# The run-up of a 32-head attention stage, written anew: one batch's queries at a time, sums in quarters, halves on ScalarE and VectorE

### What is the reference?

```python
x = x + _L0_xattn_ref(_layernorm(x, axis=-1), ctx_2048, L0_xattn_Wq, L0_xattn_Wk, L0_xattn_Wv)
x = x + _L0_ffn_ref(_layernorm(x, axis=-1), ...)
...                        # three more attention and three more feed-forward blocks

def _L0_xattn_ref(x, context, Wq, Wk, Wv):   # x: b x 100 x 256, context: b x 1444 x 256
    q = x @ Wq.T
    k_raw = context @ Wk.T
    v_raw = context @ Wv.T
    # 32 heads of 8; k and v are interleaved in one 512 wide row
    q = _rmsnorm(q)        # t * rsqrt(mean(t * t) + 1e-6), per head
    k = _rmsnorm(k)
    scores = einsum('bhnd,bhmd->bhnm', q, k) * 8 ** -0.5
    return einsum('bhnm,bhmd->bhnd', softmax(scores), v)   # heads put side by side
```

### Which lines change?

- Queries: only batch 0's are normalised, split, turned and spread into `qbd` ahead of the steps; batch 1's norm is taken in steps 0 to 1, its halves in steps 3 to 5, it is turned in step 10 and spread by GpSimd in step 11.
- Sums of squares: ahead of the steps only those of the weights and of batch 0's context; batch 1's in four quarters, in steps 1 to 4, its scale in steps 6 and 7.
- Halves: the high halves move from GpSimd to ScalarE, and each piece is done in two parts, one a step (with VectorE's low half), in steps 3 to 18. `WHOLE` goes from 6 to 8.
- Memory: `vs` has 9 columns a head instead of 32, so its two large memsets go; VectorE clears two PSUM banks instead, and GpSimd clears `qbd` a batch at a time.
- Loads: the weights come ahead of the context, and batch 0's context in two parts.
- `keep_warm` matmuls are fewer in the run-up, but 11 instead of 2 at its start, which now wait only for the f32 identity.

```diff
-WARM_START = 2
+WARM_START = 11
-WHOLE = 6
+WHOLE = 8
-SPLITS = [(0, 1), (0, 2), (1, 0), (1, 1), (1, 2), (0, 0)]
-SPLIT_STEPS = [3, 4, 6, 9, 12, 15]
+SPLITS = [(0, 2), (1, 0), (1, 1), (1, 2), (0, 0), (0, 1)]
+QUARTER_STEPS = [1, 2, 3, 4]
+SCALE_STEP = 6
+TURN_STEP = 10
+PLACES_STEP = 11
+WEIGHTS_STEPS = [3, 4]
+SPLIT_STEPS = [[5, 6], [8, 9], [11, 12], [13, 14], [15, 16], [17, 18]]
...
 # Setup.pool
-        gpsimd.memset(vs[:, VS // 2:], 0.0).then_inc(cleared, 1)
-        gpsimd.memset(self.qbd[:].bitcast(F32), 0.0).then_inc(cleared, 1)
-        pool.wait_ge(cleared, 3)
         gpsimd.memset(vs[:, :, :, HD0:HD0 + 1], 1.0).then_inc(cleared, 1)
+        self.clear(0)
 # Setup.dve
-        vector.memset(self.vs[:, 0:VS // 2], 0.0).then_inc(self.cleared, 1)
+        for bank in self.sums_banks:
+            vector.memset(self.k.psum[:, bank, 0:4 * S], 0.0).then_inc(self.flushed, 1)
 # Setup.pe
-        pe.wait_ge(self.ident_ready, 2)
+        pe.wait_ge(self.ident_ready, 1)
...
 # ContextParts
-    def high(self, pool, n):
-        b, p = SPLITS[n]
-        src, hi, _ = self.piece(b, p)
-        self.k.nc.gpsimd.tensor_scalar(hi, src, self.up[:, b:b + 1], None, ALU.mult).then_inc(self.high_ready, 1)
+    def high(self, act, n, w):
+        b, src, hi, _ = self.piece(n, w)
+        act.wait_ge(self.scales_ready, b + 1)
+        self.k.nc.scalar.activation(hi, src, ACT.Copy, scale=self.up[:, b:b + 1]).then_inc(self.high_ready, 1)
...
 # Queries
+    def pool_places(self, pool):
+        pool.wait_ge(self.turned_ready, 1)
+        for h in range(4):
+            self.k.nc.gpsimd.tensor_copy(self.place(1, h), self.turned1[32 * h:32 * h + 32]).then_inc(self.placed, 1)
+            pool.wait_ge(self.placed, h + 1)
+        pool.sem_inc(self.qbd_ready, 1)
...
 # run_pe
-                pe.wait_ge(queries.qbd_ready, 2 * B)
-                pe.wait_ge(parts.roots_ready, 1)
+                pe.wait_ge(queries.qbd_ready, 2 + b)
...
-                        k.psum[32 * h:32 * h + 32, PV + g // 4, (g % 4) * S:(g % 4 + 1) * S],
+                        k.psum[32 * h:32 * h + HD0 + 1, PV + g // 4, (g % 4) * S:(g % 4 + 1) * S],
...
-        queries.pe_project(pe, ln.xt_ready)
+        queries.pe_project(pe, ln.xt_ready, start.flushed)
         project(0)
-        keep_warm(k, KT, 8)
-        queries.pe_turn(pe)
-        keep_warm(k, KT, 7)
+        queries.pe_turn(pe, 0)
+        keep_warm(k, KT, 1)
...
 # run_act, ahead of the steps
-        queries.act_norms(act)
+        queries.act_square(act, 0)
+        queries.act_norm(act, 0)
+        queries.act_square(act, 1)
+        act.wait_ge(wkv_in, 16)
+        parts.squares(act, 1, Wkv[:], wide_scratch[:, 0:4 * D].rearrange("p (w n) -> p w n", w=DC))
+        queries.act_places(act)
+        norm(0)
+        queries.act_norm(act, 1)
+        act.wait_ge(ctx_in[0], 16)
+        act.wait_ge(ctx_in[1], 16)
+        parts.squares(act, 0, ctxT[:, 0], wide_scratch[:, 0:DC * M].rearrange("p (w m) -> p w m", w=DC))
+        parts.scale_act(act, 0, SCALES)
...
 # heads32
-    vs = sb("vs", [P, VS, H0, 32])
+    vs = sb("vs", [P, VS, H0, HD0 + 1])
+        sp.dma_start(Wkv[:], WkvT_dram.rearrange("(c p) n -> p c n", p=P)).then_inc(wkv_in, 16)
+        for n, (b, at) in enumerate(((0, slice(0, MOFF[PIECE])), (0, slice(MOFF[PIECE], M)), (1, slice(0, M)))):
+            sp.dma_start(ctxT[:, b, :, at], ctxT_dram[b].rearrange("(c p) m -> p c m", p=P)[:, :, at]).then_inc(ctx_in[n], 16)
```

More of the change, by code:

```diff
@@ L164, with __init__ @@
 class Setup:
-    def __init__(self, k, x_dram, prefetch, vs, qbd, cleared):
+    def __init__(self, k, x_dram, prefetch, vs, qbd, cleared, sums_banks):
         self.k, self.x_dram, self.prefetch, self.vs, self.qbd, self.cleared = k, x_dram, prefetch, vs, qbd, cleared
-        self.x_in, self.ident_cleared, self.ident_ready, self.eps_ready = (k.sem(n) for n in ("x_in", "id0", "id", "eps"))
+        self.sums_banks = sums_banks
+        self.x_in, self.ident_cleared, self.ident_ready, self.eps_ready, self.flushed = (
+            k.sem(n) for n in ("x_in", "id0", "id", "eps", "flushed"))
     def sp(self, sp):
@@ L180, in pool, with clear @@
                              base=0, pattern=[[-1, P]], channel_multiplier=1).then_inc(self.ident_ready, 1)
-        gpsimd.memset(vs[:, VS // 2:], 0.0).then_inc(cleared, 1)
-        gpsimd.memset(self.qbd[:].bitcast(F32), 0.0).then_inc(cleared, 1)
-        pool.wait_ge(cleared, 3)
         gpsimd.memset(vs[:, :, :, HD0:HD0 + 1], 1.0).then_inc(cleared, 1)
+        self.clear(0)
+    def clear(self, b):
+        self.k.nc.gpsimd.memset(self.qbd[:, b].bitcast(F32), 0.0).then_inc(self.cleared, 1)
     def act(self, act):
@@ L297, in begin @@
         self.sums_counted = 0
-        self.sums, self.ones = sb("sums", [P, B + 1]), sb("ones", [P, P])
+        self.sums, self.ones = sb("sums", [P, 2 + QUARTERS]), sb("ones", [P, P])
         self.pow2, self.ups, self.undos = sb("pow2", [P, B + 1]), sb("ups", [P, B + 1]), sb("undos", [P, B + 1])
-        self.undo_kv = sb("undo_kv", [P, B])
-        self.sums_ready, self.ones_ready, self.everywhere, self.step, self.scales_ready = (
-            sem(n) for n in ("sums", "ones", "every", "step", "scales"))
@@ L303, in begin, with squares @@
-        self.logs, self.logs_ready, self.roots_ready = sb("logs", [P, B + 1]), sem("logs"), sem("roots")
+        self.undo_kv, self.logs = sb("undo_kv", [P, B]), sb("logs", [P, B + 1])
+        self.sums_ready, self.ones_ready, self.everywhere, self.scales_ready, self.logs_ready, self.roots_ready = (
+            sem(n) for n in ("sums", "ones", "every", "scales", "logs", "roots"))
         self.wh_ready, self.wl_ready, self.high_ready, self.low_ready = (sem(n) for n in ("wh", "wl", "high", "low"))
-    def squares(self, act, n, squares, arrived):
-        src = self.ctxT[:, n] if n < B else self.Wkv[:]
-        act.wait_ge(arrived, 16)
+    def squares(self, act, column, src, scratch):
@@ L318, in scale_pe @@
+    def scale_pe(self, pe, phase, bank):
         pe.wait_ge(self.ones_ready, 1)
[L319 to L350, removed]
+        out = self.k.psum[:, bank, self.columns(phase)]
+        if phase == 0:
+            pe.wait_ge(self.sums_ready, 2)
+            last = self.k.nc.tensor.matmul(out, self.ones[:], self.sums[:, 0:2], start=True, stop=True)
+        else:
+            pe.wait_ge(self.sums_ready, 2 + QUARTERS)
+            for n in range(QUARTERS):
+                last = self.k.nc.tensor.matmul(out, self.ones[:], self.sums[:, 2 + n:3 + n], start=(n == 0), stop=(n == QUARTERS - 1))
@@ new lines, in scale_pe, with scale_act, scale_dve @@
+        last.then_inc(self.everywhere, 1)
+    def scale_act(self, act, phase, bank):
+        at = self.columns(phase)
+        act.wait_ge(self.everywhere, phase + 1)
+        self.k.nc.scalar.activation(self.logs[:, at], self.k.psum[:, bank, at], ACT.Ln, bias=self.k.eps[:, 2:3]).then_inc(self.logs_ready, 1)
+        act.wait_ge(self.logs_ready, phase + 1)
+        self.k.nc.scalar.activation(self.pow2[:, at], self.logs[:, at], ACT.Exp, scale=-0.5).then_inc(self.roots_ready, 1)
+    def scale_dve(self, dve, phase):
+        v, at = self.k.nc.vector, self.columns(phase)
+        link = lambda ins: self.k.link(dve, ins)
+        own, b = slice(at.start, at.start + 1), slice(phase, phase + 1)
+        dve.wait_ge(self.roots_ready, phase + 1)
+        link(v.tensor_scalar(self.pow2[:, at].bitcast(U32), self.pow2[:, at].bitcast(U32), 0x7F800000, None, ALU.bitwise_and))
+        v.tensor_scalar(self.up[:, b], self.pow2[:, own], 2.0 ** 14, None, ALU.mult)
+        link(v.tensor_scalar(self.ups[:, at], self.pow2[:, at], 2.0 ** 14, None, ALU.mult))
+        v.reciprocal(self.undo[:, b], self.ups[:, own])
+        link(v.reciprocal(self.undos[:, at], self.ups[:, at]))
+        v.tensor_tensor(self.undo_kv[:, b], self.undos[:, own], self.undos[:, 1:2], ALU.mult).then_inc(self.scales_ready, 1)
+        dve.wait_ge(self.scales_ready, phase + 1)
@@ L380, in __init__, with turned, place, pe_project @@
         self.qs = sb("qs", [S, B, H0, SPLIT, HD0], F16)
-        self.squares = scratch[:, 0:DC * M].rearrange("p (w m) -> p w m", w=DC)
+        self.turned1 = sb("turned1", [P, G0, S], F16)
         self.q_done, self.sq_ready, self.ssq_ready, self.ln_ready, self.rq_ready = (sem(n) for n in ("q", "sq", "ssq", "ln", "rq"))
[L383 to L392, removed]
+        self.qn_ready, self.qh_ready, self.qs_ready, self.qt_done, self.qbd_ready, self.turned_ready, self.placed = (
+            sem(n) for n in ("qn", "qh", "qs", "qt", "qbd", "turned", "placed"))
+        self.Q, self.QT = banks
+    def turned(self, b):
+        return self.k.psum[:, self.QT[b], :].bitcast(F16).rearrange("p (g n) -> p g n", g=G0)[:, :, 0:S]
+    def place(self, b, h):
+        return self.qbd[32 * h:32 * h + 32, b, :, h, :]
+    def pe_project(self, pe, xt_ready, flushed):
         k = self.k
         pe.wait_ge(self.w_in, 16)
+        pe.wait_ge(flushed, B)
```

(152 more changed lines are left out.)

96 lines of the change are left out of this document (43 added, 53 removed).

### Where does the old version spend its time?

How to read it: one execution, slowest core, us unless ns; L and a number is a source line. 1 busy time by engine, 2 the same in 40 slices (tenths; PEclk the granted TensorE clock), 3 DMA queues, 4 the chain that set the end, 5 groups by cost and what they waited for, 6 DMA issues and landing times.

```text
span 636.6 us, 16063 instructions; the slowest of 8 cores (629.5 to 636.6 us)
## 1 busy us (share of the span) xinstructions
PE 597.7 (94%) x6721; PEld 464.2 (73%) x6721; DVE 432.4 (68%) x1039; ACT 332.3 (52%) x707; POOL 101.5 (16%) x132
## 2 busy tenths in 40 slices
PE   5899999999999999999899999999999999999995
PEld 3557777788996899454577786555778789998595
DVE  5799887656436455797878886986888855435315
ACT  3667876783223223676666664756666633224310
POOL 4264441110320034000000000000000003750000
PEclk9899999999999999999999999999999999999887
DMA  8930000000569235200000000000000001558000
GB/s 239 295 106 4 4 5 4 4 5 1 152 206 325 72 100 193 105 2 1 0 1 2 1 1 1 2 1 0 1 2 2 1 2 56 193 183 227 15 1 13
DMA packets 17330, 40.24 MB, mean 63 GB/s; under 512 B 1922, under 2 KB 12038, under 8 KB 17002
## 3 DMA queue, kind: packets, MB, share of 16 engines
q1 hardware_dynamic: 17258, 39.22, 19.3%
HBM read 39.01 MB, written 0.20 MB: 62 GB/s over the span
## 4 chain that ended last, share of the span: by engine, by line
PE 71%; ACT 13%; DVE 11%; issue 3%; DMA 1%; POOL 0%; DVEq 0%; ACTq 0%; POOLq 0%
PE psum L936 11%; ACT g_pr L1821 7%; PE psum L1658 7%; PE psum L1719 6%; PE psum L943 6%; PE psum L603 5%; PE psum L589 5%; PE psum L559 4%; PE psum L1743 4%; PE psum L1729 3%; PE psum L1313 2%; PE psum L1334 2%; PE psum L1677 2%; DVE g_mx L1912 2%; PE psum L1756 2%
## 5 line engine op out<-in xcount | busy, mean ns | idle before, releaser
L1001 POOL TENSOR_TENSOR m_h<-m_hu,m_WB 128x200 f32<-128x200 f32 x56 | 37.0, 665 | 395.1 <-ACT m_WB L989 351.6
L672 ACT ACTIVATE a_pr<-psum 128x800 f32<-128x800 f32 (+1 forms) x96 | 77.2, 834 | 18.9 <-PE psum L589 17.0
L936 PE MATMUL psum<-XT,W 128*128 128x200 f32 x448 | 84.9, 335 | 0.1
L1719 PE MATMUL psum<-g_KT,g_QT 128*100 128x512 f16 (+1 forms) x288 | 67.9, 369 | 8.9 <-ACT g_pr L1821 8.2
L936 PEld LDWEIGHTS psum<-XT,W 128*128 128x128 f32 x448 | 75.4, 190 | 0.6 <-DMA W<-in_L_W 0.5
L1832 ACT ACTIVATE g_pt<-psum 128x500 f16<-128x500 f32 (+1 forms) x96 | 44.5, 500 | 49.3 <-PE psum L1729 49.3
L1658 PE MATMUL psum<-g_Wkv,ctx_parts 128*128 128x512 f16 (+1 forms) x288 | 68.4, 379 | 0.0
L1924 DVE TENSOR_TENSOR g_pt<-psum,g_pt 128x500 f16<-128x500 f32 (+1 forms) x96 | 51.5, 566 | 22.9 <-ACT g_pt L1832 22.9
L1821 ACT ACTIVATE g_pr<-psum,g_nb,g_pos 100x512 f32<-100x512 f32 x64 | 60.5, 957 | 11.4 <-DVE g_nb L1917 11.4
L1719 PEld LDWEIGHTS psum<-g_KT,g_QT 128*100 128x100 f16 x288 | 32.8, 124 | 36.9 <-ACT g_pr L1821 18.8
L1051 DVE SCALAR_TENSOR_TENSOR m_a<-m_th,psum 128x200 f32<-128x200 f32 x56 | 20.2, 361 | 55.5 <-ACT m_th L976 55.4
(11 more groups left out here) (276 smaller groups left out, 996.2 us busy)
## 6 DMA issues: line engine op xcount, KB each, us to landing
W<-in_L_W SPq DMA_DIRECT2D x28, 768.0 KB, 5.1
c_values<-in_ctx SPq DMA_DIRECT2D x4, 1280.0 KB
h_ctxT<-in_ctxT SPq DMA_DIRECT2D x2, 1444.0 KB, 12.2
g_Wq<-in_L_Wq SPq DMA_DIRECT2D x1, 2048.0 KB, 17.6
g_Wo<-in_L_Wo SPq DMA_DIRECT2D x1, 2048.0 KB, 23.1
c_values<-in_ctx SPq DMA_DIRECT2D x8, 82.0 KB
h_Wkv<-in_L_WkvT SPq DMA_DIRECT2D x1, 512.0 KB, 10.9
g_raw<-in_L_Wk SPq DMA_DIRECT2D x1, 512.0 KB, 7.9
```

What stands on the lines that cost most here:

```text
L672: nc.scalar.activation(pr[0:m, n % 2, r, :, :], k.psum[0:m, bank:bank + 2, 0:4 * S], ACT.Exp).then_inc(exp_done, 1)
L936: last = nc.tensor.matmul(k.psum[:, at + c % BUF, 0:T], weights.gate_up(first + c, n, w), k.XT[:, w, :], start=(w == 0), stop=(w == DC - 1))
L1719: last = nc.tensor.matmul(k.psum[0:S, SC + g, 0:n], QT[:, q, h, :], KT[:, key, h // GRP, g * BANK:g * BANK + n], start=(j == 0), stop=(j = ...
```

### How long did it take before?

| what | us |
|---|---|
| median of 3 runs | 636.82 |
| the profiled execution's own time | 638.64 |
| span of its slowest core (core 2) | 636.6 |
| spans of the other cores | 629.5 to 636.1 |
| TensorE busy in the span | 597.7 |
| VectorE busy | 432.4 |
| ScalarE busy | 332.3 |
| GpSimd busy | 101.5 |

### What did the forecast say?

Bound: a serial run-up, then TensorE's chain of projections every 4.66 us from step 3. Run-up 8.7 us shorter, less 0.9 and 1.5 us given back, makes 6.3 us: 630.5 us, range 626.8 to 634.3.

### Faster or slower?

New time over old: 0.9966, so close to no change.

The kernel after took 634.66 us (median of 8 runs, 633.24 to 635.19) against 636.96 us before (median of 8, six of them from 635.92 to 637.26). The ratio is 0.9966, with a 95% interval from 0.9954 to 0.9977: faster, by 0.34%. Forecast were 630.5 us, with 626.8 to 634.3. In some executions the cores of a die had a lower granted clock and the time was some per cent longer (644.19 and 702.15 us among the eight before); ratios and single times leave these out, and experiments 1 to 4 have too few executions left for a ratio.

The account below looks back on a forecast made before the run.

Parts of the forecast that it names:

- Layer norm 2.3 us sooner: Start of the run-up: halved, earlier qbd clear and no vs clearings free the layer norm's statistics, 2.3 us less.
- Batch 1's queries off VectorE's front, 2 us: Run-up: VectorE no longer normalises and splits batch 1's queries ahead of the first tile's readout, about 2 us less.
- One sum over a context and half the spreading off ScalarE's front, 4.4 us: Run-up: ScalarE's sum over batch 1's context with its readout, and half the spreading, leave the front, 4.4 us less.
- Two more tiles projected from f32, 0.9 us: First-stage steps: two more tiles projected from f32, at 1.72 instead of 1.29 us each, 0.9 us lost.
- ScalarE late by its halves, 1.5 us: Sixteen steps: with the high halves ScalarE is at about 4.4 of 4.66 us, so some steps wait, 1.5 us lost.
- GpSimd's spreading hides behind a step: First-stage steps: GpSimd's spreading of batch 1's queries hides behind a step, with no loss counted.
- Every microsecond of the run-up comes off the span: Run-up before the first exponential: all time saved shortens the whole, since later blocks follow in series; 8.7 us saved.

Follow-up runs that it names:

- experiments 1 to 4: Against the kernel after: context values loaded in ninth step, 635.04 us; GpSimd's copies one a step, 632.25; both, 636.95; high halves back on GpSimd, 632.43 and 632.53.

### Why was the prediction right in its run-up and wrong in its sum?

It forecast 630.5 us; the kernel took 634.66. It moved the way that was forecast, by 2.3 us instead of 6.3, and in the profiled executions the cores that end last owe most of what they won to the clock near the end.

**The main cause.** The run-up became 9.8 us shorter, but the first stage gave most of it back: its end came 3.4 us sooner on the median core, and 1.3 us sooner on the last one (148.7 instead of 150.0 us). On the cores that end last the largest loss is TensorE standing still while the DMA engines loaded data for a later block. On three of eight cores it stood for 2.4 to 2.5 us in step 5, inside a group of products without a wait, and its granted clock then fell to 0.50 (1.2 GHz) for a stretch; these cores needed 8.2 to 8.5 us from tile 4 to 5, where the others needed 5.0 to 5.4. With the same kernel, and those 2.96 MB loaded after the stage, every core needed 5.0 to 5.1 us, and all began the next block by 145.3 us (148.7 in the kernel after). With the load in the ninth step instead the standstills were there, at 57 to 69 us, on all cores, the longest of a core 1.1 to 4.6 us. So they come with the load, and not with the step alone. In the kernel before, TensorE came to step 5 only at about 41 us, when the loads were over (core 2; length; busy time of PE, PEld, DVE, ACT, POOL; granted clock; busy share of the DMA engines; GB/s):

```profile
41.00:51.00 10.00, 9.99 (x308) 7.06 (x304) 9.60 (x17) 7.64 (x13) 4.92 (x6) 1.00 0.03 10
```

The run-up's own gain moved that step into the end of the loads.

With the load after the stage the kernel took 628.8 us, ratio to the kernel before 0.9836, against 0.9966 for the kernel after. Not all of that is the load's: on that chip the kernel before had two to four cores at a low clock in every execution (638.45 to 639.61 us), and the kernel with the load after the stage in only one of five (633.3 us; the others 628.25 to 628.89). Like with like, 633.3 against 639.2 us, it is 5.9 us faster than the kernel before.

What TensorE waits for can be read from the DMA packets. The page of the kernel after lists a queue of instructions, whose packets have 16384 bytes:

```profile
q8 instruction: 53, 0.87, 0.6%
```

53 packets for 6733 matmuls are one in 127. Between 30 and 75 us the traces of the kernel after and of the four variants run with this load still inside the stage have 37 pauses of TensorE of over 1 us for 'issue', and each of them ended 1.28 to 1.62 us after a packet of this queue had landed. They all come ahead of one of four matmuls, the 471st, 1103rd, 1229th or 1355th in order, the last three of them 126 apart. Late in the stage, at 131 to 140 us, with the DMA engines 0 to 5% busy, single pauses of up to 1.10 us ended 1.4 to 1.6 us after a packet too; the longer ones came only with a load. On core 7 of the kernel after TensorE stopped at 36.18 us, the packet landed at 37.18, and the products went on at 38.69. With the load after the stage the packet on that core landed at 34.25 us, and the same product, the 471st, began at 37.60 us without a pause. So TensorE waited for its next instructions. That their packet came late because data stood ahead of it is shown by the moved load alone; no view shows the order within the DMA engines. The Trainium skill, page "Runtime: NRT & Kernel Launch", section "Instruction fetch mechanics", says that each engine's sequencer streams its instructions through a DMA queue of its own while it executes, at a cost that is mostly hidden. The queue agrees with this case's trace; the hiding does not, beside a load of 100 to 300 GB/s or right behind it: there the pauses reached 2.5 us in the kernel after, and 5.5 us with the load in the ninth step and the copies one a step.

**Step by step.**
- *Layer norm 2.3 us sooner.* Right: its statistics end at 4.57 instead of 6.83 us.
- *Batch 1's queries off VectorE's front, 2 us.* Right as far as a difference tells: the norm of tile 0 came 4.65 us sooner in all, which leaves 2.35 for it.
- *One sum over a context and half the spreading off ScalarE's front, 4.4 us.* Right: tile 0 to 1 took 5.38 instead of 9.70 us, 4.3 less. Altogether 9.0 us at tile 1 and 9.8 at the first exponential, where 8.7 were forecast.
- *Two more tiles projected from f32, 0.9 us.* Right in itself, but the list was short: batch 1's scale now takes its own sum over partitions in step 6, eight f32 matmuls, 1.05 us together, on TensorE, that nothing hides. Both together make some 1.9 of the 2.1 us by which tile 5 to 9 is longer (20.43 against 18.32 us) even with no load beside it.
- *ScalarE late by its halves, 1.5 us.* Wrong. With them put back on GpSimd the stage was not shorter by that (tile 5 to 9 20.76 against 21.04 us, tile 10 to 23 65.47 against 64.95), and the time, 632.4 to 632.5 us, was as far under that of the kernel before, 0.4%. Half a piece took ScalarE up to 0.71 us and not the estimated 0.5, and even so its work, some 4.6 us, fit in a 4.66 us step.
- *GpSimd's spreading hides behind a step.* Wrong, by 1.0 to 1.4 us: with the copies one a step tile 10 to 23 took 63.9 instead of 65.0 us, and, without loads in the stage, 63.55 instead of 64.94. Four copies in a row, 4.64 us, stand in the way of VectorE, whose key halves took 1.02 and 1.29 us instead of 0.49 and 0.76. The Trainium skill, page "SBUF — State Buffer", section "SBUF: two separate sides", says that VectorE and GpSimd share one pair of ports, which one instruction holds to its end while the other blocks, and that a VectorE operation with two inputs in SBUF beside a GpSimd operation that reads SBUF is such a case; the trace agrees, with VectorE subtractions that take 0.76 us for two and 1.29 us beside a copy.
- *Every microsecond of the run-up comes off the span.* This is the step that failed. Of the 9.8 us the median core kept 3.4 at the end of the stage and the last core 1.3, where the sum left 6.3 for every core: a step that comes sooner also meets loads that it did not meet before, and the pauses for instructions took 3.4 us from the last core (148.7 against 145.3 us with the load after the stage) and 1.7 us from the median one (145.7 against 144.0). Without the standstill the account of a core closes to half a microsecond: 9.0 won by tile 1; 0.7 lost from tile 4 to 5, 2.1 from 5 to 9, 1.3 from 10 to 23; 0.6 won from 9 to 10: 5.5 us, and the medians of the next block's beginning are 149.1 before and 144.0 with the load after the stage, 5.1 us. So the forecast 6.3 us were 1.2 us too many even without the load. With the copies one a step besides, the median was 142.6 us, 6.5 us sooner than before.

**What lies behind the first stage.** A part of the time is no matter of the stage. Near the end the granted clock falls on some cores, and on which ones, and for how long, changes. One row from the stretches of core 2 of the kernel before, core 7 of the kernel after, and core 7 with the load after the stage, in this order:

```profile
592.00:608.00 16.00, 16.00 (x71) 9.94 (x70) 4.83 (x12) 5.29 (x12) 0.00 (x0) 0.81 0.02 6
```

```profile
592.00:608.00 16.00, 16.00 (x81) 11.12 (x80) 4.83 (x12) 5.29 (x12) 0.00 (x0) 0.83 0.01 2
```

```profile
592.00:608.00 16.00, 15.27 (x115) 12.68 (x113) 5.30 (x15) 6.08 (x14) 0.00 (x0) 1.00 0.00 1
```

From the next block's beginning to the end these cores took 487.8 us (636.6 less 148.8), 484.1 and 481.9. In the profiled execution of the kernel before, cores 2 and 3 were at 0.81 for 43 to 44 us from about 589 us on, and the other six took 481.4 to 481.9 us. In that of the kernel after all eight cores were at 0.81 from 589 to 594 us on, but for 4.3 to 15.2 us only, and took 482.3 to 484.1 us. With the load after the stage only cores 0 and 1 fell, for some 45 us, and took 487.4 us. So of the 3.8 us between the two profiled spans (636.6 and 632.8) 0.1 come from the first stage and 3.7 from the rest: the first stage alone accounts for little of what was won on the cores that end last. Likewise 3.6 of the 5.8 us between the kernel after and the one with the load after the stage (632.8 and 627.0 on core 7) are the stage's.

Whether cores fall so changes from chip to chip. On the chip that ran the kernel with the load after the stage, two to four cores of the kernel before had a mean clock of 0.981 to 0.985 in each of five executions and ended 4 to 6 us behind the others. On the chip that ran the load in the ninth step, the copies one a step and the halves on GpSimd, no core of its two executions fell below 0.995, and they took 634.63 and 635.09 us, no more than the kernel after on its own chip. In the eight of the kernel after no core fell below 0.988. Why the low clock lasted less long in the kernel after is open; no run was made to tell. The Trainium skill, page "TensorE: Matmul & The Clock Gate", section "Seeing it yourself", tells of a limiter of the current that takes a whole die to 13/16 of its clock (0.81) once three cores of it run dense matmuls; the level agrees with the 0.81 here, but in the kernels before and after all eight cores ran at 1.00 from 45 us to about 589 us, and in the kernel before only cores 2 and 3 of their die fell.

### What carries over to other kernels?

A shorter run-up pulls all later work forward into loads that used to be over by then, so ask which loads it will meet, and put data that is needed much later behind the stretch in which TensorE issues many short instructions; moved by a little, they only hurt elsewhere (635.0 us with the load in the ninth step beside 634.6 and 635.1 before; 628.8 us with it after the stage beside 638.5 to 639.6 before, on another chip). Follow the gain tile by tile on all cores: the median core kept 3.4 of the 9.8 us at the end of the stage (149.1 to 145.7), the last one 1.3 (150.0 to 148.7). And when work moves to an idle engine, look at what it shares with the busy one: four short copies in a row on GpSimd cost 1.0 to 1.4 us, the halves put back on GpSimd half a microsecond.

### What was not expected of the hardware?

- TensorE, 94% busy, can stand still for 1.1 to 5.5 us, even in the middle of products that wait for no semaphore, while the DMA engines move data; it went on 1.28 to 1.62 us after a packet of its instructions had landed. With the load after the stage, and the DMA engines at 0 to 4% in the same steps, its pauses stayed under 1 us. Not every pause for 'issue' is of this kind: in the kernel before all eight cores paused for 1.13 us at about 100 us, with a DMA share of 0.00 and no such packet in it or in the microsecond before it; there the program waits until VectorE has read the first batch's outputs. After the pause of 2.51 us in the kernel after, and the one of 2.08 us with the load in the ninth step, a stretch was granted 0.50 of the clock.
- The pause differs between cores that run the same program: 0.50 us on core 1 and 2.51 us on core 7 at the same instruction, with the DMA engines 67% and 89% busy from 34 to 36 us. On core 1 the packet of instructions had landed 1.0 us before the pause began, on core 7 1.0 us after.
- Products with 9 stationary columns take what those with 32 took: 56.6 us for 1536 after, 56.4 us before. Their weight loads, which overlap the products, took 91 instead of 110 ns each.
